# Segment sums with edge rows as weights and 48 one-hot columns as the moving operand

### Which function is being tuned?

```python
h = relu(layernorm(x))
e = concat([h[row], edge_attr], axis=1) @ w1.T + b1
e = elu(batchnorm(e, bn1_w, bn1_b))
s = segment_sum(e, col, num_segments=n)      # the change is in this sum
agg = s / maximum(cnt, 1)[:, None]
out = concat([h, agg], axis=1) @ w2.T + b2
return x + elu(batchnorm(out, bn2_w, bn2_b))
```

### Which lines change?

The edge rows become the weights and the one-hot columns the moving operand; a product then comes out channel by node, in the place that the second transpose wrote before. Copy and second transpose are gone, and VectorE's addition waits for the product itself. The one-hot buffer is packed at 48 columns in place of 64 and is no longer cleared. The sum's products run group by group, and they wait for the additions of the pair before last where they waited for the copy.

```diff
-        one_hot = sb("one_hot", [P, NPS, 2, K, HALF])
-        win_rows = sb("win_rows", [P, 2, C])
+        one_hot = sb("one_hot", [P, NPS, 2, K, WIN])
...
                 pe.wait_ge(elu_ready, m + 1)
                 pe.wait_ge(hot_ready, m + 1)
-                wait(pe, rows_copied, m)
-                for k in range(K):
-                    for g in range(groups):
-                        last = pe.matmul(ps[g * HALF:(g + 1) * HALF, 4, 0:C], one_hot[0:rows, q % NPS, g, k, :],
+                wait(pe, win_added, 2 * (m - 1))
+                for g in range(groups):
+                    for k in range(K):
+                        last = pe.matmul(ps[:, 6 + q % 2, g * HALF:g * HALF + WIN],
                                          m_buf[0:rows, q % NPS * 2 + g, k * C:(k + 1) * C],
-                                         start=(k == 0), stop=(k == K - 1), tile_position=(0, g * HALF))
+                                         one_hot[0:rows, q % NPS, g, k, :], start=(k == 0), stop=(k == K - 1))
                 last.then_inc(win_ready, 1)
-
-            def turn_windows(it, q, groups):
-                m = it * PU + q
-                used = groups * HALF
-                pe.wait_ge(rows_copied, m + 1)
-                wait(pe, win_added, 2 * (m - 1))
-                pe.transpose(ps[:, 6 + q % 2, 0:used], win_rows[0:used, q % 2, :], ident[0:used, 0:used]).then_inc(win_turned, 1)
...
-            def copy_rows(it, q, groups):
-                m = it * PU + q
-                used = groups * HALF
-                act.wait_ge(win_ready, m + 1)
-                wait(act, win_turned, m - 2 + 1)
-                act.activation(win_rows[0:used, q % 2, :], ps[0:used, 4, 0:C], ACT.Copy).then_inc(rows_copied, 1)
...
-            dve.memset(one_hot[:, :, :, :, :].rearrange("p n g k w -> p (n g k w)"), 0.0).then_inc(hot_cleared, 1)
-            dve.wait_ge(hot_cleared, 1)
...
-                dve.wait_ge(win_turned, it * PU + q + 1)
+                dve.wait_ge(win_ready, it * PU + q + 1)
```

More of the change, by code:

```diff
@@ L241, in gnn_kernel @@
         elu_ready = sem("elu_ready")
-        hot_cleared = sem("hot_cleared")
         iota_kept = sem("iota_kept")
@@ L245, in gnn_kernel @@
         win_ready = sem("win_ready")
-        rows_copied = sem("rows_copied")
-        win_turned = sem("win_turned")
         win_added = sem("win_added")
@@ L729, in turn_c @@
                         windows(before, slot, 2, P)
-                    before, slot = norm(it, q - 3, PU)
-                    if exists(before):
-                        turn_windows(before, slot, 2)
             pe.wait_ge(flag_ready, 1)
@@ L739, in _ @@
                 windows(TURNS, SHORT // 2 - 2, 2, P)
-                turn_windows(TURNS, SHORT // 2 - 3, 2)
                 windows(TURNS, SHORT // 2 - 1, 2, P)
-                turn_windows(TURNS, SHORT // 2 - 2, 2)
                 windows(TURNS, SHORT // 2, 1, TAIL_ROWS)
-                turn_windows(TURNS, SHORT // 2 - 1, 2)
-                turn_windows(TURNS, SHORT // 2, 1)
             with pe.Else():
@@ L878, in turn_c @@
                     exponent(it, q, 2, P)
-                    before, slot = norm(it, q - 2, PU)
-                    if exists(before):
-                        copy_rows(before, slot, 2)
             act.wait_ge(flag_ready, 1)
@@ L888, in _ @@
                 exponent(TURNS, SHORT // 2, 1, TAIL_ROWS)
-                copy_rows(TURNS, SHORT // 2 - 2, 2)
-                copy_rows(TURNS, SHORT // 2 - 1, 2)
-                copy_rows(TURNS, SHORT // 2, 1)
             with act.Else():
@@ L1068, in sum_hot @@
                 wait(dve, win_ready, m - NPS + 1)
-                hot(one_hot[0:rows, q % NPS, 0:groups, :, 0:WIN].rearrange("p g k w -> p (g k) w"),
+                hot(one_hot[0:rows, q % NPS, 0:groups, :, :].rearrange("p g k w -> p (g k) w"),
                     count(it, 2 * q), groups, rows, iota_row).then_inc(hot_ready, 1)
```

### Where does the old version spend its time?

The page is one execution under the profiler, slowest core; times in us unless marked ns, Lnnn a source line. Parts: engine busy times, 40 slices in busy tenths (PEclk is TensorE's granted clock), DMA queues, the critical chain, the costliest instruction groups (busy, mean ns, idle before and its releaser), DMA issues.

```text
span 2520.7 us, 42448 instructions
## 1 busy us (share of the span) xinstructions
PE 1802.0 (71%) x12227; PEld 1335.8 (53%) x12227; DVE 927.0 (37%) x2172; ACT 787.5 (31%) x1261; POOL 1752.1 (70%) x1819
## 2 busy tenths in 40 slices
PE   5766666666666666666666666666666599999996
PEld 4544445444444444544445444444444478888883
DVE  6322222222222222222222222222222478888886
ACT  5322222222222222222222222222222255555554
POOL 5777777777777777777777777777777645555543
PEclk8888887888888887788887888888888799999997
DMA  6545444544445444454454444545445477677751
GB/s 175 178 157 160 155 162 153 158 160 155 162 153 164 154 155 161 153 158 159 154 162 152 155 162 153 164 153 159 158 153 165 141 254 238 233 242 237 243 183 51
DMA packets 163489, 424.88 MB, mean 169 GB/s; under 512 B 33640, under 2 KB 53502, under 8 KB 163451
## 3 DMA queue, kind: packets, MB, share of 16 engines
q1 hardware_dynamic: 113116, 321.73, 35.9%
q0 software_dynamic: 50048, 102.50, 16.2%
q10 hardware_dynamic: 288, 0.26, 0.0%
HBM read 315.50 MB, written 108.86 MB: 168 GB/s over the span
## 4 chain that ended last, share of the span: by engine, by line
POOL 60%; issue 19%; PE 17%; DMA 2%; DVE 1%; ACT 1%; DVEq 0%; POOLq 0%; SPq 0%; ACTq 0%
POOL edge_buf L511 58%; PE ps L701 7%; PE ps L712 7%; PE ps L722 2%; POOL edge_buf L544 1%; DMA edge_buf<-p_table,src_idx 1%; PE ps L776 0%; PE ps L777 0%; PE ps L662 0%; DVE edge_buf L929 0%; DMA x_sb<-in_x 0%; DMA p_table<-edge_buf 0%; ACT edge_buf L914 0%; ACT edge_buf L916 0%; DMA edge_buf<-z_edges 0%
## 5 line engine op out<-in xcount | busy, mean ns | idle before, releaser
L511 POOL DMA_INDIRECT edge_buf<-p_table,src_idx x1564 | 1479.5, 946 | 487.4 <-issue 475.1
L662 PEld LDWEIGHTS ps<-ident,edge_buf 128*128 128x128 f32 x3128 | 498.9, 238 | 994.1 <-DMA edge_buf<-p_table,src_idx 958.0
L662 PE MATMUL ps<-ident,edge_buf 128*128 128x128 f32 x3128 | 556.5, 334 | 643.3 <-DMA edge_buf<-p_table,src_idx 643.3
L988 DVE BATCH_NORM_STATS2 stats<-edge_buf 128x512 f32 (+1 forms) x384 | 266.6, 694 | 1390.7 <-ACT edge_buf L843 1388.3
L843 ACT ACTIVATE edge_buf<-ps,vecs 128x512 f32<-128x512 f32 x391 | 268.5, 687 | 1466.5 <-PE ps L662 1466.5
L659 PE MATMUL ps<-edge_buf,wT 128*128 128x512 f32 (+1 forms) x782 | 543.2, 783 | 0.0
L544 POOL TENSOR_SCALAR edge_buf<-edge_buf,bn_k 128x1024 f32<-128x1024 f32 x196 | 233.8, 1193 | 213.4 <-PE ps L701 197.5
L650 PE MATMUL ps<-ident,edge_buf 128*128 128x128 f32 x1564 | 299.3, 326 | 0.6 <-DVE flag L972 0.6
L866 ACT ACTIVATE edge_buf<-ps,minus_one 128x1024 f32<-128x1024 f32 x196 | 218.0, 1112 | 198.6 <-PE ps L701 198.6
L1063 DVE SCALAR_TENSOR_TENSOR edge_buf<-edge_buf,ps 128x1024 f32<-128x1024 f32 x196 | 237.7, 1213 | 18.9 <-ACT edge_buf L866 10.4
L650 PEld LDWEIGHTS ps<-ident,edge_buf 128*128 128x128 f32 x1564 | 236.6, 172 | 0.8 <-issue 0.8
(11 more groups left out here) (93 smaller groups left out, 548.2 us busy)
## 6 DMA issues: line engine op xcount, KB each, us to landing
edge_buf<-in_edge_attr SPq DMA_DIRECT2D x130, 768.0 KB
z_edges<-edge_buf SPq DMA_DIRECT2D x130, 768.0 KB, 3.5
edge_buf<-z_edges SPq DMA_DIRECT2D x130, 768.0 KB, 4.2
edge_buf<-p_table,src_idx POOLq DMA_INDIRECT x1564, 2.5
p_table<-edge_buf SPq DMA_DIRECT2D x7, 448.0 KB, 3.0
agg<-inverse_counts SPq DMA_DIRECT2D x31, 101.0 KB, 4.5
out<-edge_buf SPq DMA_DIRECT2D x12, 256.0 KB, 2.3
x_sb<-in_x SPq DMA_DIRECT2D x1, 896.0 KB, 6.9
```

Of the source, the lines that this page charges most:

```text
L511: pool.indirect_dma_start(out=g_buf[0:rows, n % U, k * C:(k + 1) * C], out_offset=None, in_=p_dram[:, :], in_offset=bass.IndirectOffsetOnA ...
L662: last = pe.matmul(bank[:, k * rows:(k + 1) * rows], g_buf[0:rows, s, k * C:(k + 1) * C], ident[0:rows, 0:rows], start=False, stop=(k == K ...
L988: dve.bn_stats(own, z_buf[:, s % EB, 0:K * rows]).then_inc(z_counted, 1)
```

### How long did it take before?

| | before |
|---|---|
| median of 3 runs | 2526.07 us (2525.74 to 2526.64) |
| the profiled execution | 2522.5 us, span 2520.7 us |
| busy share of TensorE, GpSimd, VectorE, ScalarE | 71%, 70%, 37%, 31% |
| sum products, line 712: records, busy | 3128, 215.3 us |
| block transposes, line 701: records, busy | 1564, 209.6 us |
| copy of the sums, ELU, one-hot: instructions | 196 each |

### Faster or slower?

| | before | after |
|---|---|---|
| median | 2526.36 us (4 runs) | 3058.35 us (4 runs, 3051.39 to 3061.31) |
| ratio to before | | 1.21, 95% interval 1.2077 to 1.2123 |
| the profiled execution | 2522.5 us, span 2520.7 us | 3056.28 us, span 3054.5 us |

The kernel became 21% slower, 532 us. The loss lies in the ELU stage: the clock line of the page after, in 40 slices of the span (tenths of the full clock), shows it.

A forecast was written before the change was run, and what follows sets the result against it. TensorE was taken to bound the ELU stage at the full clock. Products add 0.86 to 0.99 us per pair, the transpose saves 0.25: 120 to 145 us, less about 10 hidden; 2526 + 124 = 2650 us, range 2600 to 2725.

The forecast's parts named there:

- TensorE sets the pace, at the full clock: ELU stage: TensorE sets the pace, busy for 306.96 of 310 us at the full clock in the profile before.
- A 128-column float load binds: Sum records: a load of some 110 ns cannot hide under 48 streamed columns; 107 to 115 ns per record against 53.
- 120 to 145 us over 196 pairs: ELU stage: the time added by slower sum products, less the removed second transpose, over all pairs.
- some 10 us of waits that would hide: TensorE: being slower, it hides about 10 us of today's waits on other engines.
- 0.61 to 0.74 us: Per pair on TensorE: plus 0.86 to 0.99 us for the products, minus 0.25 us for the second transpose.
- a pair of 2.29 us: TensorE's time for one pair of groups before the change, from one sum to the next.
- a wait of 0.17 us behind the sum: TensorE, behind the 16 sum records: a wait of 0.17 us per pair, taken as kept after the change.
- the 1.02 us that the transposes took with the wait behind them: TensorE before the change: the eight transposes of the next pair, from 2204.00 to 2205.02, left as they were.
- The rival on the fast side: Sum loads overlap, a record stays at 53 ns, only 0.25 us go: near 2485 us; chance of a faster kernel 0.12.

### Why was the prediction wrong?

The direction was right: slower, with a chance of 0.85. The size was not: 2650 us (2600 to 2725) was forecast, 3058 us came. The main cause is TensorE's granted clock, which no term of the sum had. It fell from 1.00 to 0.50 in the ELU stage, and the sums and the untouched transposes nearly doubled, from 2.62 us per pair in the first pairs to 5.02 us. With 128 columns streamed in place of 48 under the same weight loads, and a third PSUM bank for the sums in both kernels, the clock was 1.00 and the time 2599 us; with 48 columns it was 0.50 and 3056 us. That is 457 us between the two levels of the clock. It agrees with 196 pairs times the 2.36 us between a pair of 5.02 us and one of 2.66 us, 463 us.

Point by point:

- **TensorE sets the pace, at the full clock.** That TensorE sets the pace held. The full clock is the step that failed: it was carried over from the profile before. There TensorE streamed 128 columns per 64-column load and stood at 1.00. After the change it is no less busy in the records (310 of 310 us), but streams 48 columns per 128-column load and stands at 0.50. The kernel before lost the full clock too, behind a pause of 3.92 us near the start of the stage, and had it back about 6 us later; the changed kernel fell behind a pause of 1.61 us and did not get it back. The Trainium skill, page "TensorE: Matmul & The Clock Gate", section "What's actually happening", says that the clock gate's ratio follows how busy TensorE has recently been. In this trace busy records were not enough: 310 us busy of 310 us, at 0.50. Which activity is counted no run here isolates.
- **A 128-column float load binds, at about 107 to 115 ns per record and 1.71 to 1.84 us per sum.** Right at the full clock. There the 16 records of a sum took 1.72 us with 48 columns streamed (the first pairs of the changed kernel), 1.76 us with 96 and 1.78 us with 128, or 108 to 111 ns each. At the half clock, where the changed kernel spent almost the whole stage, a sum took 3.25 us, 203 ns per record. The Trainium skill, same page, section "LDWEIGHTS (loading the stationary operand)", gives columns / 1.2 in ns for a load, an estimate of 107 ns for 128 columns. The distance between records at the full clock, 108 to 111 ns, agrees; the recorded length of one load (192 ns) and the 203 ns at the half clock do not.
- **120 to 145 us over 196 pairs, less some 10 us of waits that would hide.** Too much even at the full clock. Loads and the dropped second transpose together cost 74 us, 2599 us against 2525 us, with the third bank and 128 columns. The terms that were mis-sized are the idle times around the products. The prediction added its 0.61 to 0.74 us to a pair of 2.29 us, 2.90 to 3.03 us. It kept a wait of 0.17 us behind the sum and the 1.02 us that the transposes took with the wait behind them. In the run transposes and sum follow each other without a wait, 0.88 us and 1.78 us, 2.66 us per pair. The 10 us of hidden waits were an allowance that no run measured by itself.
- **A wait that was missed.** The edit moves the wait for VectorE's additions from the second transpose to the sum, one pair earlier. At the full clock this makes a loop: a sum's end frees the one-hot buffer, VectorE fills it and then adds, and the next sum waits for that. With two banks and 128 columns the kernel took 2741 us, with three 2599 us: 142 us. At the half clock it costs next to nothing: in the changed kernel the products of the sum waited 1.9 us in all for the additions, and with the third bank added to it the kernel took 3056 us in place of 3058 us, which lies within the spread of the runs. The terms therefore do not simply add. In the order third bank and 128 columns, then two banks, then 48 columns, they are 74, 142 and 317 us; that is 533 us for the 532 us measured, as the time of the kernel before differs a little from chip to chip (2524.85 to 2526.36 us).
- **The rival on the fast side, near 2485 us, if loads overlap fully and a record stays at 53 ns.** The loads did not allow it (108 ns). It seems to have had little room besides: when the sums of the kernel before streamed 48 of the 128 channels, TensorE was busy for 263 of 310 us in place of 307, and the kernel took 2527 us in that one run, as before. That run kept the copy and the second transpose, so it does not show what their removal alone would bring.

What the runs show of the clock is the way back. With 96 or 128 columns per 128-column load the stage began at 0.50 and was at 1.00 by the end of the first sum. With 48 columns and two banks the clock rose in the transposes ahead of the first sum, fell in the sum behind a pause of 1.6 us and stayed low; with the third bank it began low and stayed low. With bursts of dense products ahead of every six pairs it fell 14 times, each time close behind a pause of about 1.1 us or more, and rose only within a burst (2978 us in one run). With 48 columns under 64-column loads it came back by itself. What stays open is which part of the mix the clock answers to, and why some pauses of 1.1 us tip it and others do not.

### What carries over to other kernels?

Count a product's weight loads as well as its columns: with 128-column float weights, 48 streamed columns in place of 128 shortened a sum at the full clock only from 1.78 to 1.72 us, and cost the clock. Do not take a clock from the old profile as given when the mix of loads and columns changes; give its loss a term and a chance of its own. The nearly doubled length of instructions that nobody touched is the sign that the clock fell. And when a copy or a stage between two engines is removed, look where its waits go: a wait that moves one step earlier can close a loop, and one more buffer opens it again.

### What did the runs show of the hardware?

- TensorE can be busy without a gap and stay at 0.50 for a whole stage: 310 us busy of 310 us, in loads of 128 float columns with 48 columns streamed each and transposes between.
- More streamed columns made the same loads faster: 128 in place of 48 took the kernel from 3056 to 2599 us.
- The same mix can run at either level: with bursts ahead of every six pairs it ran at 1.00 in one stretch of 148 us and at 0.50 in another of 20 us. In that execution each of the 14 falls came close behind a pause of about 1.1 us or more, and the clock rose only within bursts.
- With 128 columns streamed per 128-column load the clock rose from 0.50 to 1.00 in the first sum of the stage; with 48, in the run with the third bank, it stayed at 0.50 for the 977 us of the sums.
- A load of 128 float columns took 192 ns in a product, 140 ns in a transpose, 98 ns as bf16 (medians of the kernel before). Products with loads of the first kind followed each other at 108 to 111 ns per record at the full clock.
